# A decoder layer's scan loop: shorter prologue chain, longer ScalarE passes, and a new route for the last two pairs of states

## The chip, the cores and the metric

The kernel runs on the 8 cores of one Trainium2 chip. Each core computes 128 tokens of the output (4 sequences of 256 tokens, two cores to a sequence), with no exchange between cores. The metric is the device time of one execution in microseconds, that of the slowest core. Before the change the median of three runs is 82.88 us (82.79 to 83.21).

The engines have the profile's names: PE (TensorE, the matmuls), PEld (its weight loads), DVE (VectorE), ACT (ScalarE), POOL (GpSimd), SP (SyncE, which issues most DMAs).

## What is computed

The layer is a state-space block (Mamba), a cross attention and a feed-forward block with quantized weights and activations, each added to its input and normalized:

```python
x = _layernorm(x + _L0_attn_ref(x, Win, Wconv, bconv, Wx, Wdt, bdt, Wout, A_log, D))
x = _layernorm(x + _L0_xattn_ref(x, ctx_1024, Wq, bq, Wk, bk))
x = _layernorm(x + _L0_ffn_ref(x, W1, W2))

# in _L0_attn_ref (DI = 512 channels, N = 16 states, R = 128)
dA = exp(A * dt);  dBu = dt * Bm * hs
h = dA_t * h + dBu_t              # for every token, channel and state
y = einsum('bdn,bn->bd', h, C_t)
y = (y + hs * D) * silu(gate)
out = einsum('bdl,hd->blh', y, Wout)

# in _L0_ffn_ref: weights as round(w / mean|w|) clipped to -1, 0, 1; activations as 8 bit numbers
h = silu(_bitlinear(x, W1));  return _bitlinear(h, W2)
```

## The kernel before

All is laid out with channels on the 128 partitions: the 512 channels are four chunks. A core takes 256 tokens into the scan (its own 128 and the 128 before them, as a start for the states).

**Prologue.** Input projections (`proj`), the convolution of 4 taps (`first_tap` on ACT, `earlier_taps` on DVE; chunk 3's earlier taps on POOL), `silu`, then the projections to dt, B and C. B and C come out as rows `bc_rows`; they are stored to memory and loaded back broadcast over all partitions, as `Cb` (C's rows) and `Bb` (two rows of B), by DMAs that SP issues at L296 to L304.

**The loop.** Two states of one chunk are a pair; 4 chunks of 8 pairs are 32 steps. For each step:

- ACT makes the decays, two activations of 255 columns (`decays`, L734), up to 12 steps ahead (`DECAY_RING`);
- PE makes the input terms, uT times a diagonal of B, in a bank of PSUM (`input_terms`, L463), at most 4 such steps ahead (`RING`). For the eighth pair of every chunk POOL makes them instead, from `u` and `Bb`, into `ub` in SBUF (L883);
- DVE runs the scan over 512 columns (`scan_states`, L1050);
- POOL multiplies the own tokens' states by C's rows (`apply_c`, `hc`, L895);
- PE transposes both products and sums them in the chunk's bank `y` (`sum_y`, L483), 4 slots behind (`LAG_Y`).

When a chunk's 8 pairs are summed, DVE multiplies by the gate (`apply_gate`, `z`, L1058), PE transposes (`z_transpose`, L512), ACT copies with a factor of a half (`read_z`, `zT`, L740), and PE multiplies by Wout (`add_z`; for the last chunk `acc_last_z`, L531).

**Other work in the loop.** The attention (`query_key`, `read_qk`, `energy`, `exp_energy`, `att_transpose`) and the weights of the feed-forward block (mean of |w| by `abs_w1`, `abs_w2`, `sum_weights`, `weight_mean`; then `scale_weights` and `sign_weights` on ACT) are put between the steps. Every engine's program is written out in order: a slot `s` runs from 0 to 35, and the tables `PE_AT`, `ACT_AT`, `POOL_AT` and `DVE_AT` say in which slot an engine does which other piece of work. Semaphores alone join the engines; an engine that waits holds up all that stands behind it in its own program.

**The tail.** After the last chunk comes the second norm (`second_norm`, from L1076), quantization, the two products of the feed-forward block and the last norm. ACT loads a table of functions after the last `read_z` and takes the signs of w2 there.

Of the kernel before, what the change touches and what calls it, by code (L numbers as in the profile page):

```python
# [101 lines left out]
def decoder_layer(nc, xT_d, win_d, vec_d, ident_d, wx_d, wing_d, wbc_d, wdt_d, ctxT_d, wqk_d, wnat_d, woutT_d,  # L102
                  w1_d, w2_d, c_d, b_d, out_d):
    with ExitStack() as ctx:
# [210 lines left out]
        def _(pe):  # L315
# [75 lines left out]
            def dt_proj(part):  # L391
                lo, hi = DT_PARTS[part]
                name = f"dt{part}"
                if part == 0:
# [2 lines left out]
                for c in range(lo, hi):
                    mm = nc.tensor.matmul(bank(name)[:, (c - lo) * T:(c - lo + 1) * T], wdt[:, c * P:(c + 1) * P],
                                          dtin[:, :], start=True, stop=True, skip_group_check=True)
                mm.then_inc(full(name), 1)  # L400
# [125 lines left out]
            def acc_last_z():  # L526
# [102 lines left out]
        def _(act):  # L629
# [600 lines left out]
```

## Time and profile before

| | before |
|---|---|
| median of 3 runs | 82.88 us (82.79 to 83.21) |
| profiled execution, its own time | 82.95 us |
| its span on the slowest core (core 3) | 81.2 us |
| spans of the 8 cores | 78.3 to 81.2 us |
| busy: PE / DVE / ACT / POOL on core 3 | 86% / 76% / 73% / 56% of the span |

The span runs from the first to the last instruction of the slowest core; 1.75 us of the execution's time lie outside it. The rows further down are of core 3, in us from the span's start. An engine's rows overlap a little: an instruction's time reaches some 0.1 us (on PE 0.16 us) into the next one's, so what an instruction costs its engine is the distance from its start to the next start.

### The profile page before, as it was taken

What the parts mean: (1) busy time and instruction counts of PE and PEld (TensorE: products, weight loads), DVE (VectorE), ACT (ScalarE), POOL (GpSimd) and SP (SyncE); (2) the same over time, 40 slices, a digit from 0 to 9 for tenths busy, and PEclk for the clock granted to TensorE, in tenths of its full rate; (3) what the DMA queues carried; (4) which work ended last, traced back from release to release, by engine and by line L of the source; (5) the groups of instructions that cost most, each with busy time, mean ns of one, the idle gap of its engine ahead of it and who ended that gap; (6) DMA issues with size and microseconds to landing.
All of it is one profiled execution on the core that took longest, in us unless ns stands there. A gap on an engine that the chain in (4) does not pass through costs nothing.

```text
span 81.2 us, 1231 instructions; the slowest of 8 cores (78.3 to 81.2 us)
## 1 busy us (share of the span) xinstructions
PE 70.2 (86%) x387; PEld 55.6 (69%) x387; DVE 61.7 (76%) x101; ACT 59.2 (73%) x128; POOL 45.0 (56%) x69
## 2 busy tenths in 40 slices
PE   4999499979998949999999999999999779698700
PEld 4977299858766828899898899988897454243400
DVE  1003584597899999999999999999999629649370
ACT  4247646579999909699999999999992089363630
POOL 3010896049958799646949589996698304000000
PEclk9999999999999999999999999999999999999999
DMA  1767999300999992000000000000000000000001
GB/s 5 237 179 143 297 304 326 145 9 0 88 290 274 379 384 85 0 4 0 0 0 4 8 0 0 0 0 0 0 0 0 0 8 0 0 0 0 0 0 65
DMA packets 3210, 6.56 MB, mean 81 GB/s; under 512 B 498, under 2 KB 1924, under 8 KB 2948
## 3 DMA queue, kind: packets, MB, share of 16 engines
q1 hardware_dynamic: 3060, 6.35, 27.0%
q10 hardware_dynamic: 144, 0.13, 0.5%
q8 instruction: 3, 0.05, 0.2%
q14 instruction: 3, 0.02, 0.1%
HBM read 6.34 MB, written 0.14 MB: 80 GB/s over the span
## 4 chain that ended last, share of the span: by engine, by line
ACT 33%; DMA 21%; PE 17%; DVE 15%; issue 5%; SPq 4%; POOL 2%; DVEq 0%; ACTq 0%
ACT decay L734 17%; DMA Bb<-b_rows 11%; DMA win<-in_win 8%; DVE h L1050 4%; ACT w2f L712 3%; ACT w1q L721 3%; SPq L279 3%; ACT w1f L712 2%; PE bank L351 2%; PE bank L463 2%; PE bank L361 2%; DMA c_rows<-bc_rows 2%; PE bank L483 2%; DVE hmax L1101 2%; POOL ub L883 2%
## 5 line engine op out<-in xcount | busy, mean ns | idle before, releaser
L1050 DVE TENSOR_TENSOR_SCAN h<-decay,bank 128x512 f32<-128x512 f32 x28 | 32.5, 1202 | 0.9 <-PE bank L463 0.7
L895 POOL TENSOR_TENSOR hc<-h,Cb 128x256 f32<-128x256 f32 x31 | 25.2, 826 | 7.8 <-DVE h L1050 6.6
L463 PE MATMUL bank<-diag_B,uT 128*128 128x256 f32 x112 | 28.6, 382 | 0.5 <-DVE uT L1016 0.5
L734 ACT ACTIVATE decay<-dt,negA 128x255 f32<-128x255 f32 x64 | 27.8, 501 | 0.0
L463 PEld LDWEIGHTS bank<-diag_B,uT 128*128 128x128 f32 x112 | 19.5, 190 | 2.5 <-DVE uT L1016 0.8
L483 PE MATMUL bank<-ident,hc 128*128 128x128 f32 x64 | 12.1, 277 | 1.7 <-POOL hc L895 1.5
L483 PEld LDWEIGHTS bank<-ident,hc 128*128 128x128 f32 x64 | 8.3, 141 | 4.8 <-POOL hc L895 2.3
L869 POOL TENSOR_TENSOR diag_B<-ident,bc 128x512 f32<-128x512 f32 x6 | 6.2, 1056 | 3.8 <-DVE diag_B L994 3.8
L492 PE MATMUL bank<-w1q,identb 128*128 128x512 bf16 x27 | 6.2, 379 | 0.0
L1050 DVE TENSOR_TENSOR_SCAN h<-decay,ub 128x512 f32<-128x512 f32 x4 | 5.9, 1482 | 0.0
L333 PE MATMUL bank<-xT,win 128*128 128x256 f32 x16 | 4.8, 450 | 1.2 <-DMA win<-in_win 1.1
L883 POOL TENSOR_TENSOR ub<-u,Bb 128x512 f32<-128x512 f32 x4 | 5.1, 1274 | 0.6 <-DMA Bb<-b_rows 0.6
L957 DVE SCALAR_TENSOR_TENSOR conv<-bank,vec,conv 128x255 f32<-128x255 f32 (+2 forms) x9 | 4.3, 481 | 1.3 <-ACT conv L641 0.9
L333 PEld LDWEIGHTS bank<-xT,win 128*128 128x128 f32 x16 | 3.3, 226 | 2.6 <-DMA win<-in_win 1.8
L320 PE MATMUL bank<-ones 128*128 128x128 f32 x16 | 3.8, 431 | 1.2 <-DVE ones L949 1.2
L492 PEld LDWEIGHTS bank<-w1q,identb 128*128 128x128 bf16 x27 | 2.6, 98 | 3.1
L320 PEld LDWEIGHTS bank<-ones 128*128 128x128 f32 x16 | 3.5, 330 | 1.2 <-DVE ones L949 1.2
L703 ACT ACTIVATE w2q<-w2f 128x512 bf16<-128x512 f32 x4 | 2.5, 620 | 1.9 <-DMA w2f<-in_w 1.9
L740 ACT ACTIVATE zT<-bank 128x128 f32<-128x128 f32 x4 | 1.1, 272 | 3.3 <-PE bank L512 3.3
L951 DVE TENSOR_SCALAR negA<-negA 128x64 f32<-128x64 f32 x1 | 0.2, 196 | 4.3 <-ACT negA L772 4.3
L911 POOL TENSOR_TENSOR std<-vareps,phalf 128x1 f32<-128x1 f32 x1 | 0.6, 568 | 4.5 <-DVE vareps L1082 4.5
L712 ACT ACTIVATE w2f<-w2f,winv 128x512 f32<-128x512 f32 x4 | 2.9, 729 | 0.0
(136 smaller groups left out, 110.7 us busy)
## 6 DMA issues: line engine op xcount, KB each, us to landing
w1f<-in_w SPq DMA_DIRECT2D x1, 1024.0 KB, 10.0
w2f<-in_w SPq DMA_DIRECT2D x1, 1024.0 KB, 11.1
Cb<-c_rows SPq DMA_DIRECT2D x1, 768.0 KB, 7.6
wing<-in_wing SPq DMA_DIRECT2D x1, 512.0 KB, 10.8
win<-in_win SPq DMA_DIRECT2D x3, 128.0 KB, 5.0
woutT<-in_woutT SPq DMA_DIRECT2D x1, 384.0 KB, 9.9
xT<-in_xT SPq DMA_DIRECT2D x1, 256.0 KB, 4.0
wx<-in_wx SPq DMA_DIRECT2D x1, 256.0 KB, 7.0
```

Of the source, the lines that this page charges most:

```text
L320: nc.tensor.matmul(bank("bc")[:, 0:P], ones[:, 0:P], ones[:, 0:P], start=True, stop=True)
L333: mm = nc.tensor.matmul(bank(name)[:, 0:T], win[:, c, k, :], xT[:, k, :], start=(k == 0), stop=(k == HK - 1))
L463: mm = nc.tensor.matmul(inputs(step).rearrange("p (j t) -> p j t", j=2)[:, :, half * M:(half + 1) * M], uT[:, c, half, :], diag_B[:, half, ...
L483: mm = nc.tensor.matmul(bank(f"y{c}")[:, 0:P], hc[:, step % HC_RING, j, :], ident[:, :], is_transpose=True, start=False, stop=(n + j == N ...
L492: nc.tensor.matmul(bank("q2T1"), identb[:, :], w1q[:, 0, 0:512], start=True, stop=True)
L712: nc.scalar.activation(w, w, ACT.Copy, scale=winv[:, which:which + 1], bias=ROUND).then_inc(wscaled_ready[which], 1)
L734: a = nc.scalar.activation(decay[:, step % DECAY_RING, j, 1:T], dt[:, c, 1:T], ACT.Exp, scale=negA[:, i:i + 1])
L869: nc.gpsimd.tensor_tensor(diag_B[:, :, n, :], ident[:, :].unsqueeze(1).unsqueeze(1).to_broadcast([P, 2, 2, P]), bc[:, :, n].unsqueeze(3).t ...
L883: nc.gpsimd.tensor_tensor(ub[:, turn % 2, :, :], u[:, c, :].unsqueeze(1).to_broadcast([P, 2, T]), Bb[:, POOL_PAIRS.index(n // 2), :, :], A ...
L895: nc.gpsimd.tensor_tensor(hc[:, step % HC_RING, :, :], h[:, step % H_RING, :, M:T], Cb[:, n:n + 2, :], ALU.mult).then_inc(hc_ready, 1)
L957: return nc.vector.scalar_tensor_tensor(out=conv[:, c, j:T], in0=bank(f"proj{c}")[:, 0:T - j], scalar=vec[:, V_CONV + c * K + K - 1 - j:V_ ...
L1050: nc.vector.tensor_tensor_scan(h[:, step % H_RING, :, :].rearrange("p j t -> p (j t)"), decay[:, step % DECAY_RING, :, :].rearrange("p j t ...
```

## The change

1. Prologue: on ACT, `first_tap(1)` goes ahead of `silu(0)`; the copy of `bc_rows` goes from ACT to DVE; the dt projections of chunks 2 and 3, which shared a bank and a signal, get a bank and a signal each. On DVE the cast of the identity goes behind the taps.
2. ACT's passes over w1 and w2: 2 of 1024 columns in place of 4 of 512. w1's mean is formed at slot 5, not 12, and ACT scales w1 at slots 9 and 10. Half of w2's scaling goes behind the loop. `read_qk` goes from DVE to ACT.
3. On DVE, `u` of chunks 2 and 3 goes from slots 7 and 8 to 4 and 5. On POOL, the input terms of the last step go from slot 28 to 25.
4. Chunk 3's last two pairs (steps 30 and 31; `LATE = 2`) no longer pass through `y`. The gate of chunk 3 is transposed in slot 9 (`gate_transpose`, `read_gT`), POOL multiplies C's last four rows by it (`gated_rows`, `Cg`, slot 22), and the states of these pairs are multiplied by `Cg`. Step 30's products are added in the bank of `zT3`, step 31's are added on DVE (`late`) and multiplied by Wout by themselves. `z` of chunk 3 covers the first six pairs and goes to slot 31, ahead of the last scan.
5. POOL's small `wback` waits for the last scan.

The core of the diff (the tables of slots are cut to one line):

```diff
-PE_AT = {"vG": STEPS + 1, "v": STEPS + 2, "gate": 3, "uT": {3: 1, 10: 2}, "qk": 8, "wsum1": 11, ...
+PE_AT = {"gate": 3, "uT": {3: 1, 8: 2}, "wsum1": 4, "g2T": 9, "qk": 9, "energy": 14, "wsum2": 15, ...
...
             def sum_y(step):
                 c, n = chunk(step)
-                if step < STEPS - 1:
-                    pe.wait_ge(hc_ready, step + 1)
-                else:
-                    pe.wait_ge(last_hc_ready, 1)
+                pe.wait_ge(hc_ready, step + 1)
+                last = N - 1 if step < STEPS - PAIRS else N - 1 - 2 * LATE
...
+            def last_z_transpose():
+
+                pe.wait_ge(hc_ready, STEPS - LATE + 1)
+                wait_free(pe, f"zT{DC - 1}")
+                for j in range(2):
+                    nc.tensor.matmul(bank(f"zT{DC - 1}")[:, 0:P], ident[:, :], hc[:, (STEPS - LATE) % HC_RING, j, :],
+                                     start=(j == 0), stop=False, skip_group_check=True)
+                wait_read(pe, f"y{DC - 1}")
+                nc.tensor.matmul(bank(f"zT{DC - 1}")[:, 0:P], z[:, DC - 1, :], ident[:, :], is_transpose=True, start=False,
+                                 stop=True, skip_group_check=True).then_inc(full(f"zT{DC - 1}"), 1)
...
                 for a in (1, 0):
-                    nc.tensor.matmul(bank(f"acc{a}")[:, 0:H], zT[:, DC - 1, :], wout2[:, a, :], start=False, stop=True,
+                    nc.tensor.matmul(bank(f"acc{a}")[:, 0:H], zT[:, DC - 1, :], wout2[:, a, :], start=False, stop=False,
+                                     skip_group_check=True)
+                pe.wait_ge(late_ready, 1)
+                for a in (1, 0):
+                    nc.tensor.matmul(bank(f"acc{a}")[:, 0:H], late[:, :], wout2[:, a, :], start=False, stop=True,
                                      skip_group_check=True).then_inc(acc_ready, 1)
...
             first_tap(0)
             read_proj3()
+            first_tap(1)
             silu(0)
-            first_tap(1)
...
+            def gated_rows():
+
+                wait_read(pool, "g2T")
+                nc.gpsimd.tensor_tensor(Cg[:, :, :], Cb[:, N - 2 * LATE:N, :],
+                                        g2T[:, :].unsqueeze(1).to_broadcast([P, 2 * LATE, M]), ALU.mult).then_inc(Cg_ready, 1)
...
             def step_of_w1():
 
+                pool.wait_ge(h_ready, STEPS)
                 pool.wait_ge(winv_ready, 1)
...
             def apply_gate(c):
-                dve.wait_ge(y_summed, PAIRS * (c + 1))
+                dve.wait_ge(y_summed, PAIRS * (c + 1) - (LATE if c == DC - 1 else 0))
...
             def last_apply_c():
...
-                nc.vector.tensor_tensor(hc[:, (STEPS - 1) % HC_RING, :, :], h[:, (STEPS - 1) % H_RING, :, M:T], Cb[:, n:n + 2, :],
+                dve.wait_ge(Cg_ready, 1)
+                slot = (STEPS - 1) % HC_RING
+                nc.vector.tensor_tensor(hc[:, slot, :, :], h[:, (STEPS - 1) % H_RING, :, M:T], Cg[:, 2:4, :],
                                         ALU.mult).then_inc(last_hc_ready, 1)
+                dve.wait_ge(last_hc_ready, 1)
+                nc.vector.tensor_tensor(late[:, :], hc[:, slot, 0, :], hc[:, slot, 1, :], ALU.add).then_inc(late_ready, 1)
```

What that moves is seen best in the order of the instructions. DVE around slots 4 to 13, before (`h` is a scan, `u` is dt times hs, `wmean` and `winv` are w1's mean and its inverse, `g` the gate, `z` chunk 0's product with it):

```order
L1050 SCALAR_TENSOR_TENSOR h<-decay,bank 128x512 x5
L981 SCALAR_TENSOR_TENSOR g<-gth,bank 128x512
L1050 SCALAR_TENSOR_TENSOR h<-decay,bank 128x512
L1012 TENSOR_TENSOR u<-dt,hs 128x256
L1050 SCALAR_TENSOR_TENSOR h<-decay,ub 128x512
L1012 TENSOR_TENSOR u<-dt,hs 128x256
L1050 SCALAR_TENSOR_TENSOR h<-decay,bank 128x512
L999 TENSOR_SCALAR qk<-bank,vec 128x256
L1000 TENSOR_SCALAR qk<-bank,vec 128x256
L1050 SCALAR_TENSOR_TENSOR h<-decay,bank 128x512 x3
L1032 TENSOR_SCALAR wmean<-bank 128x1
L1034 RECIPROCAL winv<-wmean 128x1
```

And the same stretch of DVE's program now:

```order
L1097 SCALAR_TENSOR_TENSOR h<-decay,bank 128x512 x3
L1059 TENSOR_TENSOR u<-dt,hs 128x256
L1097 SCALAR_TENSOR_TENSOR h<-decay,bank 128x512
L1079 TENSOR_SCALAR wmean<-bank 128x1
L1081 RECIPROCAL winv<-wmean 128x1
L1059 TENSOR_TENSOR u<-dt,hs 128x256
L1097 SCALAR_TENSOR_TENSOR h<-decay,bank 128x512
L1030 SCALAR_TENSOR_TENSOR g<-gth,bank 128x512
L1097 SCALAR_TENSOR_TENSOR h<-decay,bank 128x512
L1097 SCALAR_TENSOR_TENSOR h<-decay,ub 128x512
L1097 SCALAR_TENSOR_TENSOR h<-decay,bank 128x512 x4
L1106 TENSOR_TENSOR z<-bank,g 128x128
```

Both `u` and w1's mean now stand ahead of the first scan that reads `ub`, and the two `qk` are gone from DVE.

DVE at the loop's end, before, with what each instruction waits for (the scan from `ub` is the last of the 32):

```order
L1063 TENSOR_TENSOR vT<-xT,bank 128x256 [waits bank6_full]
L1050 SCALAR_TENSOR_TENSOR h<-decay,ub 128x512 [waits hc_ready,decay_ready,ub_ready]
L1071 TENSOR_TENSOR hc<-h,Cb 128x256 [waits y_summed,h_ready]
L1058 TENSOR_TENSOR z<-bank,g 128x128 [waits y_summed]
L1076 BN_STATS stats<-bank 128x6 [waits acc_ready]
```

And now:

```order
L1114 TENSOR_TENSOR vT<-xT,bank 128x256 [waits bank6_full]
L1108 SCALAR_TENSOR_TENSOR z<-bank,g 128x128 [waits y_summed]
L1097 SCALAR_TENSOR_TENSOR h<-decay,ub 128x512 [waits hc_ready,decay_ready,ub_ready]
L1123 TENSOR_TENSOR hc<-h,Cg 128x256 [waits Cg_ready,y_summed,h_ready]
L1126 TENSOR_TENSOR late<-hc 128x128 [waits last_hc_ready]
L1130 BN_STATS stats<-bank 128x6 [waits acc_ready]
```

`z` of the last chunk now stands ahead of the last scan, which it can hold up, and `late` behind it.

PE at the loop's end, before (`hc` with `ident` are the sums of steps 28 to 31; `wnat` and `vT` belong to the attention):

```order
L433 MATMUL bank<-G,wnat 128x256
L483 MATMUL bank<-ident,hc 128x128 [waits hc_ready]
L483 MATMUL bank<-ident,hc 128x128
L483 MATMUL bank<-ident,hc 128x128 [waits hc_ready]
L483 MATMUL bank<-ident,hc 128x128
L499 MATMUL bank<-G,vT 128x256 [waits bank6_read]
L499 MATMUL bank<-G,vT 128x256
L483 MATMUL bank<-ident,hc 128x128 [waits hc_ready]
...
L483 MATMUL bank<-ident,hc 128x128 [waits last_hc_ready]
L483 MATMUL bank<-ident,hc 128x128
L512 MATMUL bank<-ident,z 128x128 [waits bank7_read,bank4_read]
L531 MATMUL bank<-wout,zT 128x256 [waits bank7_read,ld_woutT3]
```

And now:

```order
L436 MATMUL bank<-G,wnat 128x256
L485 MATMUL bank<-ident,hc 128x128 [waits hc_ready]
L485 MATMUL bank<-ident,hc 128x128
L485 MATMUL bank<-ident,hc 128x128 [waits hc_ready]
L485 MATMUL bank<-ident,hc 128x128
L501 MATMUL bank<-G,vT 128x256 [waits bank6_read]
L501 MATMUL bank<-G,vT 128x256
L526 MATMUL bank<-hc,ident 128x128 [waits bank7_read,hc_ready]
...
L529 MATMUL bank<-ident,z 128x128 [waits bank4_read]
...
L549 MATMUL bank<-wout,zT 128x256 [waits bank7_read,ld_woutT3]
L549 MATMUL bank<-wout,zT 128x256
L553 MATMUL bank<-wout,late 128x256 [waits late_ready]
```

No sum into `y` waits for the last scan any more; what waits for it is the pair of products of `late`, behind those of `zT`.

## Rows read from the trace of the kernel before

**Rows 1.** Busy time: PE, PEld, DVE, ACT, POOL; clock; DMA share; GB/s; 30.09 to 62.00.

```profile
30.09:62.00 31.91, 31.91 (x197) 28.14 (x197) 31.64 (x39) 30.27 (x74) 25.34 (x31) 1.00 0.03 10
```

**Rows 2.** Timeline of PE (start, length, instructions merged [idle before, releaser]).

```profile
30.09 0.44 PE L483 MATMUL bank<-ident,hc 128*128 128x128 f32 x2 [1.22 <-POOL hc L895]
34.92 0.95 PE L444 MATMUL bank<-wsum,mean_of 128*128 128x1 f32 x8
35.73 0.68 PE L463 MATMUL bank<-diag_B,uT 128*128 128x256 f32 x2
...
61.35 0.65 PE L483 MATMUL bank<-ident,hc 128*128 128x128 f32 x4
```

**Rows 3.** Timeline of POOL around the first input terms from `Bb`.

```profile
28.09 1.27 POOL L883 TENSOR_TENSOR ub<-u,Bb 128x512 f32<-128x512 f32 x1 [0.57 <-DMA Bb<-b_rows]
...
30.87 1.64 POOL L895 TENSOR_TENSOR hc<-h,Cb 128x256 f32<-128x256 f32 x1
```

**Rows 4.** Timeline of DVE from the first scan out of `ub` on.

```profile
30.24 1.74 DVE L1050 TENSOR_TENSOR_SCAN h<-decay,ub 128x512 f32<-128x512 f32 x1
31.91 0.89 DVE L1012 TENSOR_TENSOR u<-dt,hs 128x256 f32<-128x256 f32 x1
32.72 1.21 DVE L1050 TENSOR_TENSOR_SCAN h<-decay,bank 128x512 f32<-128x512 f32 x1
33.84 0.45 DVE L999 TENSOR_SCALAR qk<-bank,vec 128x256 f32<-128x256 f32 x1
...
34.61 1.20 DVE L1050 TENSOR_TENSOR_SCAN h<-decay,bank 128x512 f32<-128x512 f32 x1
```

**Rows 5.** Timeline of ACT from the dt projections to the decays, and the first scan.

```profile
16.21 0.34 ACT L681 COPY bc_rows<-bank 32x256 f32<-32x256 f32 x1
...
17.35 0.84 ACT L669 ACTIVATE dt<-bank,vec 128x256 f32<-128x256 f32 x2 [0.39 <-PE bank L398]
...
19.51 1.30 ACT L734 ACTIVATE decay<-dt,negA 128x255 f32<-128x255 f32 x3
...
20.50 1.22 DVE L1050 TENSOR_TENSOR_SCAN h<-decay,bank 128x512 f32<-128x512 f32 x1 [0.72 <-PE bank L463]
```

**Rows 6.** Timeline of PE at the last input projection.

```profile
9.83 1.13 PE L333 MATMUL bank<-xT,win 128*128 128x256 f32 x4 [1.12 <-DMA win<-in_win]
```

**Rows 7.** Timeline of ACT at a pass over w1 and the decays behind it.

```profile
38.94 0.71 ACT L712 ACTIVATE w1f<-w1f,winv 128x512 f32<-128x512 f32 x1
39.55 0.90 ACT L734 ACTIVATE decay<-dt,negA 128x255 f32<-128x255 f32 x2
```

**Rows 8.** The chain that ended last, at the loop's end (start, length, what).

```profile
61.59 0.39 DVE vT L1063
61.98 1.58 DVE h L1050
...
63.58 0.44 DVE hc L1071
...
64.06 0.45 PE bank L483 x2
...
64.54 0.30 DVE z L1058
...
65.25 0.29 ACT zT L740
...
65.67 0.68 PE bank L531 x2
...
66.38 0.43 DVE stats L1076
```

**Rows 9.** Timeline of POOL during the last scan.

```profile
61.75 0.72 POOL L895 TENSOR_TENSOR hc<-h,Cb 128x256 f32<-128x256 f32 x1 [0.24 <-DVE h L1050]
62.56 0.98 POOL L907 TENSOR_SCALAR wback<-wmean 128x1 f32<-128x1 f32 x1
```

**Rows 10.** Timeline of ACT at the first read of the feed-forward block.

```profile
70.30 0.37 ACT L744 COPY qT<-bank 128x256 bf16<-128x256 bf16 x1 [0.90 <-PE bank L539]
```

More of the change, by code:

```diff
@@ L66 @@
     ["bc", "y0", "y2", "acc0"],
-    ["dt0", "gate", "energy", "vT", "acc1"],
-    ["dt2", "uT1", "qk", "wsum1", "wsum2", "zT0", "attT", "zT1", "zT2", "wg", "zT3", "qT", "down"],
+    ["dt0", "dt3", "gate", "g2T", "energy", "vT", "acc1"],
+    ["dt2", "uT1", "wsum1", "qk", "wsum2", "zT0", "attT", "zT1", "zT2", "wg", "zT3", "qT", "down"],
 ]
@@ L170, in decoder_layer @@
         z = sb("z", [P, DC, P])
+        g2T = sb("g2T", [P, M])
+        Cg = sb("Cg", [P, 4, M])
+        late = sb("late", [P, M])
         zT = sb("zT", [P, DC, M])
-        wsum = sb("wsum", [P, 2 * PIECES])
+        wsum = sb("wsum", [P, sum(ABS_PIECES)])
         wmean = sb("wmean", [P, 2])
@@ L262, in wait_dt, with piece @@
         def wait_dt(eng, c):
-            wait_read(eng, f"dt{min(c, 2)}")
-        def piece(tile, i):
-            size = tile.shape[1] // PIECES
+            wait_read(eng, f"dt{c}")
+        def piece(tile, i, pieces=PIECES):
+            size = tile.shape[1] // pieces
             return slice(i * size, (i + 1) * size)
@@ L389, in energy, with dt_proj @@
                 mm.then_inc(full("energy"), 1)
[L391 to L394, printed above, removed]
+            def dt_proj(c):
+                name = f"dt{c}"
+                if c == 0:
                     pe.wait_ge(ld["wdt"], 16)
                     wait_read(pe, "xdt")
[L397 to L400, printed above, removed]
+                wait_free(pe, name)
+                nc.tensor.matmul(bank(name)[:, 0:T], wdt[:, c * P:(c + 1) * P], dtin[:, :], start=True, stop=True,
+                                 skip_group_check=True).then_inc(full(name), 1)
             def u_transpose(part):
-                lo, hi = DT_PARTS[part]
+                lo, hi = UT_PARTS[part]
                 name = f"uT{part}"
@@ L581, in _ @@
             bc_transpose()
-            dt_proj(1)
-            dt_proj(2)
+            for c in range(1, DC):
+                dt_proj(c)
             u_transpose(0)
@@ L663, in gate_tanh, with softplus @@
                 nc.scalar.activation(gth[:, :], bank("gate"), ACT.Tanh, scale=0.5).then_inc(gtanh_ready, 1)
-            def softplus(part):
-                lo, hi = DT_PARTS[part]
-                wait_full(act, f"dt{part}")
-                for c in range(lo, hi):
-                    a = nc.scalar.activation(dt[:, c, :], bank(f"dt{part}")[:, (c - lo) * T:(c - lo + 1) * T], ACT.Softplus,
-                                             bias=vec[:, V_BDT + c:V_BDT + c + 1])
-                a.then_inc(read(f"dt{part}"), 1)
+            def softplus(c):
+                wait_full(act, f"dt{c}")
+                nc.scalar.activation(dt[:, c, :], bank(f"dt{c}")[:, 0:T], ACT.Softplus,
+                                     bias=vec[:, V_BDT + c:V_BDT + c + 1]).then_inc(read(f"dt{c}"), 1)
             def read_uT(part):
-                lo, hi = DT_PARTS[part]
+                lo, hi = UT_PARTS[part]
                 wait_full(act, f"uT{part}")
@@ L782, in _ @@
             nc.scalar.preload_act_table_set("softplus")
-            softplus(0)
-            read_bcT()
-            softplus(1)
-            softplus(2)
+            for c in range(DC):
+                softplus(c)
             nc.scalar.preload_act_table_set("exp_and_others")
@@ L1149, in _ @@
             read_uT0()
-            for i in range(PIECES - 1):
+            for i in range(ABS_PIECES[0] - 1):
                 abs_w1(i)
```

111 lines of the change are left out of this document (69 added, 42 removed).

## The prediction

> **What bounds the kernel now.** I read the busy times by stretch first. Between 30.09 and 62.00 us PE is busy for all of 31.91 us, DVE for 31.64, ACT for 30.27 and POOL for 25.34 [rows 1]: in the loop two engines have no gap left, and a third hardly any. So what counts is which engines lose work, not which waits go.
>
> Then I asked what starts that stretch. PE stood still for 1.22 us until 30.09, released by POOL [rows 2]. POOL had waited for the DMA of `Bb`, which ended at 28.02, then made step 7's input terms, and only then went on with `hc` [rows 3]. On this core PE's stretch therefore hangs on a DMA, and an earlier start of the scans doesn't move it.
>
> On DVE a scan takes 1.12 us from start to start (32.72 to 33.84) [rows 4]. Ahead of 30.24 DVE runs from its first scan at 20.50. That row names PE as releaser [rows 5], but PE had its first input terms long before, and step 0's two decays end at about 20.4 (three that start at 19.51 take 1.30): ACT's decays release it.
>
> Last I read the chain at the loop's end. From the end of the last scan (63.56) to the second norm's first instruction (66.38) are 2.82 us of steps that wait for each other: product, sum, gate, transposition, copy, product with Wout [rows 8].
>
> One more thing shows in the rows. The scans that read `ub` and the products `u`, which take both operands from SBUF, run longer than their work while POOL multiplies: the scan 1.74 us, `u` 0.89 [rows 4], and POOL's `hc` 1.64 beside them [rows 3] where it takes 0.72 alone [rows 9]. The last scan starts at 61.90 and ends at 63.55; POOL's `hc` ends at 62.47, and what is left, 1.08 us, is a plain scan. They take turns.
>
> **The change part by part.** Sums are against the profiled execution, 82.95 us, a span of 81.2 and 1.75 around it; the median is 0.07 lower.
>
> *Start.* On ACT the copy of 0.28 us goes (16.21 to the next start, at 16.49), and the third and fourth softplus no longer wait for one signal at 17.35; the third can run before it. The decays then start one softplus earlier, 0.38 us (0.84 for two, less 0.46). DVE takes the copy into its idle time ahead of `u`. `first_tap(1)` ahead of `silu(0)` is worth nothing here: the last input projection waits for `win` until 9.83 [rows 6], and the chain goes through it. On a core where `win` lands sooner it may be worth up to the 0.4 that a `silu` takes; I take 0. The DMAs of C and B are issued as before, so `Bb` lands as before.
>
> *PE from 30.09 on.* w1's mean (8 passes, 0.81 us, 34.92 to 35.73 [rows 2]) moves to slot 4, into the 1.22 us for which PE stands still. Of w2's mean half goes, 0.40. The gate's transposition adds 0.11, one pass of the size of a sum's. That is 1.10 us less, and PE has no other gap: the sum of step 29, the last of 61.35 to 62.00 [rows 2], ends at 60.9.
>
> *DVE.* The two `qk` go, 0.77 us (33.84 to 34.61) [rows 4]. Both `u` and w1's mean only move ahead of the stall; `u` between 0 and 0.4 us cheaper where POOL is quiet, and step 23's scan up to 0.6 dearer where POOL is now busier; I take 0 for both. With the start's 0.37 DVE is 1.14 ahead: `vT`, whose end was 61.98, ends at 60.84. Then `z` of chunk 3, now ahead of the last scan, waits for the sum of step 29 (60.9) and takes 0.30: the last scan starts at 61.25. Behind that wait only this one scan of the loop is queued on DVE, but everything after the loop hangs on it. On POOL, `wback`'s new wait has only the second norm's roots behind it, which come 4 us later. The other pieces that change slots (`energy`, the row sums, the attention's transposition, chunks 0 to 2 of `zT`) cost their engines what they did, and their readers stand a slot or more behind them: 0.
>
> *The last scan.* It took 1.58 on the chain because it met `hc` of step 30. That `hc` starts when scan 30 ends and takes 0.72 [rows 9], and `vT` and `z` now stand in between with 0.69 and a short wait; `wback` now waits for the scan's end. So 1.12; at worst 1.58. End at 62.37, 1.19 earlier.
>
> *Behind it.* DVE's way: product 0.44, `late` as long as `z` (0.30, bounds 0.2 and 0.44 from the two products in rows 8), gaps 0.06: ready at 63.2. PE's way: from 60.9 the two products of `vT`, 0.87 us (four passes, as L531's, whose first half is 0.68 with its latency), then step 30's two adds 0.44 and the transposition 0.11 to 62.35, latency 0.16, ACT's copy 0.29, zT's products 0.87, the first `late` product 0.43 and latency 0.16: 64.3. PE's way is the longer. The norm starts at about 64.3 instead of 66.38, 2.1 us earlier. By DVE's way alone it would be 63.2 and 0.7, 63.9: 2.4.
>
> *ACT.* A pass of 512 columns costs 0.61 us (38.94 to 39.55), a pair of decays 0.80 (0.90 less the 0.10 that reaches into the next) [rows 7], so one of 255 columns 0.40: 257 columns more cost 0.21, and a pass of 1024 by this slope 1.03. Four passes of 512 (2.44) become 2.06 three times in the loop (w2's absolute values, w1's scaling and signs), and w2's scaling leaves 1.03 of 2.44 in it: 2.5 us less; `qk` adds 0.8 (two of decay size) and the gate's copy 0.2. ACT gains, and was not the bound. Behind the loop it has 3.1 us of passes where it had 2.44; it waited 0.90 for its next work [rows 10], so 0.2 is left at worst, and zT's earlier copy adds 0.4.
>
> The Trainium skill's page "ScalarE: Activation LUTs", section "Rules for kernel authors", says that adds and multiplications belong on VectorE, not on ScalarE, which speaks against moving `qk`. The row puts the two on DVE at 0.77, and my figure for ACT is 0.8. By the page it would be a loss where ACT is the bound, 0.8 us back; by rows 1 DVE has 0.27 us of gaps and ACT 1.6, so it is a gain of 0.77.
>
> *Sum.* 82.95 - 2.1 = 80.85; less 0.07 for the median, **80.8 us**.
>
> **The rivals.**
>
> *Only the tail gains (81.8).* Some engine keeps the loop's pace, and step 31's scan ends at 63.5 as before. Behind it 2.82 becomes about 1.5 (DVE's way), with `z`'s 0.30 in front: 1.0 to 1.1 less. For it: all four engines are near full in rows 1. Against: PE, DVE and ACT all lose work there.
>
> *More (80.2).* `Bb` lands earlier too, on cores where the prologue gains its 0.4, and `u` is cheaper. For it: the slowest core is the one with the late `win`. Against: of eight cores one will have a late DMA again.
>
> *ACT holds the loop (81.6).* If long passes save nothing (2.44 each) and `qk` and the gate's copy cost 1.0, ACT gains only the half of w2's scaling that moves out (1.2), and its decays pace the last steps as `qk` pushes them: 0.8 back. Against: the slope from rows 7. The page on ScalarE named above would have it so.
>
> *Slower (83.3): POOL is late, and `z` holds the last scan.* In slots 19 to 26 POOL has eight `hc` (0.72), two `ub` and the new `Cg` (1.27 each, `Cg` priced by `ub`, same columns), 9.6 us and two small diagonals, in 8 scans of 1.12, 9.0. A `hc` held up by a scan costs 0.92 more. The sums stand 4 slots behind, 3.4 us less the 0.8 of a `hc`: 2.6 us of room, of which I count 2.2 used. If `Cg` and two more `hc` are held up, POOL is 2.9 us later, 2.5 beyond the room, and through the sum of step 29 this goes to `z`, the last scan and the end one for one: 80.8 + 2.5. It is slower than before from 2.6 us of added lateness on. Against: POOL has 6.6 us free in rows 1 to catch up.
>
> The Trainium skill's page "SBUF — State Buffer" tells of the pair of ports that VectorE and GpSimd share: whoever starts first holds it for the whole instruction, and the other fully blocks. Rows 3, 4 and 9 agree (`hc` 1.64, the scan 1.74). By that rule `wback`, now released by the same signal as DVE's last products, could block `late` for its own length; the row's 0.98 is a bound, of which 0.5 is hidden since PE's way is longer; by the rule the sum would be up to 0.5 higher, 81.3.
>
> **How the numbers follow.** The likeliest case has 0.68, with a range of its own from 80.3 to 81.4 (the 2.4 of DVE's way, and 0.5 for the last scan still held up). Only the tail 0.14, more 0.09, ACT 0.03, slower 0.04, nothing at all 0.02. The range from 79.9 to 81.9 leaves out less than 2 in 10. A change of under 0.5%, 0.4 us, cannot be told from none; faster than that has 0.94, within it 0.02, slower 0.04.
>
> **What would show it.** Right: ACT's first decay 0.4 us earlier; PE's stretch still starts behind POOL at `Bb`'s landing, with w1's mean ahead of it; no `qk` on DVE; `z` of chunk 3 waiting briefly for PE just ahead of the last scan; that scan at about 1.1 us; PE's products of zT ending last, not `late`. Wrong: a wait of DVE on w1's mean at slot 5 (it stands behind the first sum and so behind C's DMA), PE waiting for `hc` from slot 24 on, a wait of PE for the gate's copy ahead of `energy`, or the last scan still at 1.6.

## The result

The changed kernel takes 80.56 us (median of 4 runs, 80.24 to 81.71) against 83.04 us for the kernel before on the same chip: a ratio of 0.970, 95% interval 0.964 to 0.975. On another chip the unaltered kernel gave 0.969 (0.961 to 0.977). Some executions were disturbed on one die; the ratios and the ranges in the table of experiments leave those out.

The profiled execution took 80.54 us, a span of 78.7 on its slowest core. The chain of waits of that core (start, length, what), which had ended in [rows 8] before:

```profile
17.71 10.03 DMA Bb<-b_rows
27.81 1.28 POOL ub L918
29.09 0.70 POOL hc L935
29.83 0.44 PE bank L485 x2
...
60.10 0.44 PE bank L485 x4
60.54 0.87 PE bank L501 x4
61.40 0.44 PE bank L526 x4
61.85 0.11 PE bank L529
61.96 0.45 PE bank L508 x4
62.40 1.10 PE bank L549 x4
63.50 0.45 PE bank L553 x2
...
63.97 0.43 DVE stats L1130
```

After `Bb`'s landing and two instructions of POOL, this core's chain stays on PE from 29.83 until the second norm at 63.97, which had begun at 66.38 [rows 8]. PE's stretch starts 0.26 us earlier than before (30.09, [rows 2]). From there to the end of step 29's sum it is 30.7 us (29.83 to 60.54) where it was 31.91 (30.09 to 62.00). Busy time in a stretch of nearly the same length, 29.83 to 61.70 us, as [rows 1]:

```profile
29.83:61.70 31.87, 31.87 (x195) 28.01 (x196) 30.50 (x34) 26.43 (x63) 25.68 (x32) 1.00 0.02 5
```

PE still has no gap; DVE has 1.4 us of them, ACT now 5.4 (1.6 before). DVE's timeline at the start of that stretch, which answers [rows 4]:

```profile
24.15 0.59 DVE L1059 TENSOR_TENSOR u<-dt,hs 128x256 f32<-128x256 f32 x1
...
26.14 0.72 DVE L1059 TENSOR_TENSOR u<-dt,hs 128x256 f32<-128x256 f32 x1
...
29.63 1.22 DVE L1097 TENSOR_TENSOR_SCAN h<-decay,ub 128x512 f32<-128x512 f32 x1
30.77 2.30 DVE L1097 TENSOR_TENSOR_SCAN h<-decay,bank 128x512 f32<-128x512 f32 x2
33.74 1.22 DVE L1097 TENSOR_TENSOR_SCAN h<-decay,bank 128x512 f32<-128x512 f32 x1 [0.68 <-PE bank L467]
```

`u` stands ahead of the stall, the scan out of `ub` takes 1.22 instead of 1.74, no `qk` follows; then DVE waits 0.68 for PE's terms. At the loop's end, as [rows 8]:

```profile
59.55 0.40 DVE L1114 TENSOR_TENSOR vT<-xT,bank 128x256 f32<-128x256 f32 x1
60.57 0.29 DVE L1108 SCALAR_TENSOR_TENSOR z<-bank,g 128x128 f32<-128x128 f32 x1 [0.63 <-PE bank L485]
60.78 1.21 DVE L1097 TENSOR_TENSOR_SCAN h<-decay,ub 128x512 f32<-128x512 f32 x1
62.03 0.42 DVE L1123 TENSOR_TENSOR hc<-h,Cg 128x256 f32<-128x256 f32 x1
62.49 0.29 DVE L1126 TENSOR_TENSOR late<-hc 128x128 f32<-128x128 f32 x1
63.97 0.43 DVE L1130 BATCH_NORM_STATS2 stats<-bank 128x6 f32<-128x256 f32 x1 [1.19 <-PE bank L553]
```

`z` holds the last scan for 0.63 us, on every core within 0.01. The scan takes 1.21, and `late` is ready at 62.78, 0.72 us ahead of PE's piece of it in the chain (63.50).

**All eight cores.** One core doesn't tell what is typical, so I cut DVE's timeline of each core at four points: the first decay, the start of step 8's scan, the end of `vT`, the norm's start. Medians over the eight cores, us:

| kernel | first decay | to scan 8 | to vT's end | to the norm | norm starts |
|---|---|---|---|---|---|
| before | 18.93 | 12.78 | 29.07 | 4.40 | 65.31 |
| changed | 17.78 | 12.66 | 28.38 | 4.03 | 63.02 |
| changed, again | 17.87 | 12.52 | 28.38 | 4.03 | 62.91 |

A second reading sorts out who paces. Before, on six of eight cores the norm starts 38.29 to 38.32 us after POOL's start of `ub`, though its distance from the first decay goes from 46.1 to 46.9; on the other two, where the rows of B and C land early and POOL had last waited for DVE, it is 45.6 after the decay. So six cores were timed from POOL's `ub`. Only on two of them (the one of [rows 3] is one) did `Bb`'s landing release it. On the other four `Bb` had landed 0.3 to 0.7 earlier, and POOL came from two `hc` that had waited for C's rows (core 0 of the kernel before):

```profile
25.57 1.42 POOL L895 TENSOR_TENSOR hc<-h,Cb 128x256 f32<-128x256 f32 x2 [0.51 <-DMA Cb<-c_rows]
26.95 1.28 POOL L883 TENSOR_TENSOR ub<-u,Bb 128x512 f32<-128x512 f32 x1
```

Now DVE on seven cores has no wait of over 0.1 us from its first scan to chunk 3's `z`, while PE stands still on each of them between scan 6 and that `z`, for 0.18 to 0.72 at the longest. The norm starts 44.8 to 45.4 after the first decay on these cores, but 36.27 to 36.29 after the end of the second of the two `u` that were moved. That `u` takes 0.55 to 1.04, against 0.39 or 0.40 where POOL is quiet, since it meets POOL's `hc` or `ub` (core 4, DVE and POOL):

```profile
25.75 1.04 DVE L1059 TENSOR_TENSOR u<-dt,hs 128x256 f32<-128x256 f32 x1
```

```profile
25.23 1.27 POOL L918 TENSOR_TENSOR ub<-u,Bb 128x512 f32<-128x512 f32 x1 [0.31 <-DMA Bb<-b_rows]
```

So seven cores are paced by DVE, and what is left of the tie to POOL, and so to the DMAs, is the meeting of these `u` with POOL. Only the core shown above, where `Bb` landed latest, is timed from `ub` through PE (36.16).

### The profile page after: what moved, and what is told of

It is laid out like the page before. It is cut to its first block, busy times and chain, and to the rows that moved or that the text cites. A ratio compares the mean times of both kernels' runs of the same rounds, so it can differ in the third digit from the quotient of the medians.

```text
span 78.7 us, 1225 instructions; the slowest of 8 cores (76.9 to 78.7 us)
## 1 busy us (share of the span) xinstructions
PE 69.4 (88%) x387; PEld 55.5 (71%) x388; DVE 60.5 (77%) x101; ACT 58.2 (74%) x118; POOL 44.4 (56%) x70
## 4 chain that ended last, share of the span: by engine, by line
PE 52%; DMA 23%; DVE 12%; SPq 4%; POOL 3%; issue 2%; ACT 2%; DVEq 0%; ACTq 0%
PE bank L467 22%; DMA Bb<-b_rows 13%; DMA wx<-in_wx 8%; PE bank L485 8%; SPq L284 3%; PE bank L356 3%; PE bank L366 2%; DMA c_rows<-bc_rows 2%; PE bank L539 2%; DVE hmax L1155 2%; POOL ub L918 2%; PE bank L549 1%; PE bank L586 1%; PE bank L426 1%; PE bank L436 1%
## 5 line engine op out<-in xcount | busy, mean ns | idle before, releaser
L935 POOL TENSOR_TENSOR hc<-h,Cb 128x256 f32<-128x256 f32 x30 | 23.1, 793 | 6.0 <-DVE h L1097 3.7
L485 PE MATMUL bank<-ident,hc 128*128 128x128 f32 x60 | 11.3, 276 | 1.5 <-POOL hc L935 1.4
L485 PEld LDWEIGHTS bank<-ident,hc 128*128 128x128 f32 x60 | 7.8, 141 | 4.6 <-POOL hc L935 2.7
L338 PE MATMUL bank<-xT,win 128*128 128x256 f32 x16 | 4.3, 402 | 0.0
L691 ACT ACTIVATE dt<-bank,vec 128x256 f32<-128x256 f32 x4 | 1.8, 475 | 1.8 <-PE bank L402 1.8
L356 PE MATMUL bank<-hs,wx 128*128 128x256 f32 x8 | 2.4, 403 | 0.6 <-DMA wx<-in_wx 0.6
L1155 DVE TENSOR_REDUCE hmax<-g 128x1 f32<-128x512 f32 x2 | 1.3, 680 | 1.8 <-ACT g L775 1.8
```

Of the source, the lines that this page charges most:

```text
L338: mm = nc.tensor.matmul(bank(name)[:, 0:T], win[:, c, k, :], xT[:, k, :], start=(k == 0), stop=(k == HK - 1))
L356: mm = nc.tensor.matmul(bank("xdt")[:, 0:T], wx[:, ORDER[i], :], hs[:, ORDER[i], :], start=(i == 0), stop=(i == DC - 1))
L935: nc.gpsimd.tensor_tensor(hc[:, step % HC_RING, :, :], h[:, step % H_RING, :, M:T], factor, ALU.mult).then_inc(hc_ready, 1)
```

## The experiments

Twelve runs, each of several executions beside the kernel before; all edits are to the changed kernel, and g1 has none.

| run | us | ratio (95%) |
|---|---|---|
| e1 prologue undone | 80.56 to 81.18 | 0.977 (0.972 to 0.983) |
| e2 tail undone | 80.22 to 80.59 | 0.971 (0.966 to 0.976) |
| e3 w1's mean late | 82.68 to 83.61 | 1.003 (0.999 to 1.007) |
| e4 qk on DVE | 80.71 to 81.66 | 0.982 (0.976 to 0.988) |
| f1 passes of 512 | 81.17 to 81.79 | 0.980 (0.976 to 0.984) |
| f2 w2's sum three times | 81.22 to 82.22 | 0.983 (0.978 to 0.988) |
| f3 w1's sum behind step 8 | 81.35 to 81.75 | 0.982 (0.977 to 0.987) |
| f4 u late | 80.85 to 81.66 | 0.978 (0.974 to 0.983) |
| g1 unaltered | 80.01 to 80.36 | 0.969 (0.961 to 0.977) |
| g2 taps and cast undone | 80.41 to 81.05 | 0.976 (0.972 to 0.981) |
| g3 rows of B off the sums | 80.29 to 81.16 | 0.978 (0.971 to 0.984) |
| g4 fewer waits | 80.10 to 81.00 | 0.975 (0.969 to 0.981) |

A hundredth of the ratio is 0.83 us. The intervals are some 0.4 us to either side, so where two kernels' intervals overlap I go by their traces.

**The prologue (e1, g2).** e1 undoes all of it: dt by parts, the copy on ScalarE, the taps, the cast.

> The changed kernel with the whole prologue as before: silu(0) ahead of first_tap(1), the cast of the identity ahead of the taps, the copy of bc_rows on ACT, one signal for the dt projections of chunks 2 and 3. Theory P (my prediction: the slowest core is paced by PE from the landing of Bb on, and the prologue moves neither win nor Bb there): 80.6 to 80.7 us, no more than 0.1 above the changed kernel's 80.56. Rival S (the trace of the changed kernel has the last silu of the prologue about 0.9 us earlier on a typical core, 12.2 us instead of 13.15, and the copy of bc_rows that Bb hangs on with it): 81.4 to 81.6 us, and bc_rows copied at about 16.0 us on a typical core instead of 15.1.

> The changed kernel with two of the prologue's edits undone alone: the second tap's pass on ScalarE stands behind the first silu again, and the 16-bit copy of the identity ahead of the taps on VectorE. Undoing the whole prologue had cost 0.45 to 0.6 us. Theory T (the order of the taps is what shortens the prologue, on the slow core too): 80.9 to 81.2 us, with ScalarE's last silu 0.5 us or more later. Theory B (the bank of its own for the first step's dt and the copy of the rows on VectorE do it): 80.4 to 80.7 us.

```diff
             read_proj3()
+            silu(0)
             first_tap(1)
-            silu(0)
             first_tap(2)
...
+            dve.wait_ge(ld["ident"], 16)
+            nc.vector.tensor_copy(identb[:, :], ident[:, :])
             earlier_taps(0)
             earlier_taps(1)
             earlier_taps(2)
-            dve.wait_ge(ld["ident"], 16)
-            nc.vector.tensor_copy(identb[:, :], ident[:, :])
```

Both parts are e1's too, whose other parts are the reverse of the change's, among them:

```diff
-            for c in range(DC):
-                softplus(c)
+            softplus(0)
+            read_bcT()
+            softplus(1)
+            softplus(2)
```

ACT's timeline on the slowest core of each, before and changed, from the first softplus on; it answers [rows 5]:

```profile
15.84 0.47 ACT L669 ACTIVATE dt<-bank,vec 128x256 f32<-128x256 f32 x1 [0.97 <-PE bank L398]
```

```profile
14.79 0.47 ACT L691 ACTIVATE dt<-bank,vec 128x256 f32<-128x256 f32 x1 [1.58 <-PE bank L402]
...
18.09 1.30 ACT L758 ACTIVATE decay<-dt,negA 128x255 f32<-128x255 f32 x3
```

Undone, both cost time, e1 0.6 us and g2 0.55 by the ratios. The first decay's median is at 18.65 in e1, 18.45 in g2, 17.87 in the unaltered kernel beside g2. ACT of core 4, first in g2, then unaltered:

```profile
11.26 0.72 ACT L674 ACTIVATE hs<-conv 128x256 f32<-128x256 f32 x2 [0.72 <-DVE conv L1006]
12.68 0.42 ACT L674 ACTIVATE hs<-conv 128x256 f32<-128x256 f32 x1 [0.70 <-DVE conv L1006]
```

```profile
10.61 0.42 ACT L674 ACTIVATE hs<-conv 128x256 f32<-128x256 f32 x1 [0.71 <-DVE conv L1006]
11.92 0.72 ACT L674 ACTIVATE hs<-conv 128x256 f32<-128x256 f32 x2 [0.89 <-POOL conv L887]
```

The last `silu` ends at 13.10 and at 12.64. So the taps and the cast carry most of the prologue's gain, not only on cores with early inputs. Of the two it is the order of the taps: in both traces DVE's first tap starts 0.59 to 0.61 us after ACT's first pass on all eight cores, so in g2 the cast ahead of it held nothing up (before, it did on core 4, where its DMA landed late: 1.01). Of e1's theories neither fits: its median of 81.01 lies above P's range and below S's, and `bc_rows` is copied at 15.36 in the median, against 14.70 in the changed kernel. In g2 the median, 80.75, lies between T and B, and T's later `silu` is there (13.03 against 12.33 in the median).

**The tail (e2).** Chunk 3's last two pairs go through the sums as before, and `z` stands behind the last scan.

```diff
-                if 0 <= s - LAG_Y < STEPS - LATE:
+                if 0 <= s - LAG_Y < STEPS:
...
-                    last_z_transpose()
...
+            z_transpose(DC - 1)
...
-                dve.wait_ge(last_hc_ready, 1)
-                nc.vector.tensor_tensor(late[:, :], hc[:, slot, 0, :], hc[:, slot, 1, :], ALU.add).then_inc(late_ready, 1)
```

> The changed kernel without the new route of the last two pairs: all sums of chunk 3 go into y, then gate, transposition, copy and Wout as before; no gate transposition and no Cg. Theory P (as predicted: the chain behind the last scan is 2.82 us instead of about 2.0, while the last scan itself starts up to 0.8 us earlier because z no longer stands ahead of it): between 80.9 and 81.3 us, and 2.8 us from the last scan's end to the second norm. Rival T (the chain's own steps were the gain: 1.3 us and nothing given back ahead of the last scan): 81.8 us.

It is as fast as the changed kernel, which neither theory had. DVE of its slowest core:

```profile
58.70 0.39 DVE L1069 TENSOR_TENSOR vT<-xT,bank 128x256 f32<-128x256 f32 x1
59.01 1.65 DVE L1056 TENSOR_TENSOR_SCAN h<-decay,ub 128x512 f32<-128x512 f32 x1
60.69 0.42 DVE L1078 TENSOR_TENSOR hc<-h,Cb 128x256 f32<-128x256 f32 x1
61.64 0.29 DVE L1064 TENSOR_TENSOR z<-bank,g 128x128 f32<-128x128 f32 x1 [0.53 <-PE bank L488]
63.48 0.43 DVE L1083 BATCH_NORM_STATS2 stats<-bank 128x6 f32<-128x256 f32 x1 [1.55 <-PE bank L536]
```

From `vT`'s end to the norm it is 4.39 to 4.41 on all cores, 0.38 more than with the new route. That is less than the runs can resolve, so a gain of this size is shown by the traces and not by the time. The old route loses 0.44 in the long scan, 0.53 and 1.55 in waits; the new one loses 0.63 ahead of the scan and 1.19 behind it, because `z` and the products must pass through PE, which has no gap.

**qk (e4).**

```diff
-                if s == ACT_AT["qk"]:
-                    read_qk()
...
+                if s == 10:
+                    read_qk()
```

> The changed kernel with read_qk back on DVE, at slot 10. Theory P (PE paces the loop; in the trace of the changed kernel DVE waits 0.67 us for PE just there, and 0.6 ahead of the last z): 80.6 us, at most 0.1 more. Rival D (DVE paces the loop, as the prediction's sum had it with 0.77 us for these two instructions): 81.3 us.

Slower by 0.012 of the ratio, 1.0 us give or take 0.7: D's time. In the traces scan 8 to `vT`'s end takes 29.14 to 29.17 on all eight cores, where it took 28.36 to 28.40 on all but the one timed through PE. These 0.78 are what the two instructions cost DVE before (0.77, [rows 4]). DVE has nothing to hide them behind.

**ScalarE's passes (f1).**

```diff
-ABS_PIECES = (4, 2)
-PIECES = 2
+ABS_PIECES = (4, 4)
+PIECES = 4
```

> The changed kernel with ScalarE's passes over w1 and w2 again as two of 512 columns each, in the same slots: the same work, four more instructions for each kind of pass, about 0.2 us more apiece by the rows of before (0.71 us for 512 columns against 1.0 for 1024). Theory L (ScalarE has a lead over the scans and the longer passes are worth nothing): 80.3 to 80.8 us. Theory A (ScalarE holds the loop, the longer passes are what shortened it): 81.2 to 81.8 us, with scans waiting for decays in slots 10 to 24.

Theory A's time. The norm starts 45.84 to 45.90 us after the first decay on all eight cores, where the unaltered kernel's medians are 45.15 and 44.92: one engine paces them all. ACT of core 0, and DVE:

```profile
46.98 1.35 ACT L736 ACTIVATE w2f<-w2f,winv 128x512 f32<-128x512 f32 x2
48.21 2.12 ACT L758 ACTIVATE decay<-dt,negA 128x255 f32<-128x255 f32 x5
```

```profile
46.58 2.30 DVE L1101 TENSOR_TENSOR_SCAN h<-decay,bank 128x512 f32<-128x512 f32 x2
49.23 1.23 DVE L1101 TENSOR_TENSOR_SCAN h<-decay,ub 128x512 f32<-128x512 f32 x1 [0.34 <-issue]
```

Step 23's second decay ends at 49.14, and its scan starts 0.09 later, after a wait of 0.32 to 0.35 on all eight cores. With the long passes (core 4) the decay ended at 47.99, 0.96 ahead of its scan. So ACT is no bound, but without the longer passes it would be.

**PE's sums (e3, f2, f3).** e3 was to show w1's sum behind the landing, at slot 11, and moved `qk`'s read on ACT to slot 10.

```diff
-PE_AT = {"gate": 3, "uT": {3: 1, 8: 2}, "wsum1": 4, "g2T": 9, "qk": 9, "energy": 14, "wsum2": 15, "zT": {19: 0, 25: 1, 28: 2},
+PE_AT = {"gate": 3, "uT": {3: 1, 8: 2}, "wsum1": 11, "g2T": 9, "qk": 9, "energy": 14, "wsum2": 15, "zT": {19: 0, 25: 1, 28: 2},
...
-ACT_AT = {"uT": {4: 1, 12: 2}, "gate": 5, "qk": 12, "ex": 18, "zT": {21: 0, 27: 1, 29: 2}, "g2T": 14, "attT": 25,
+ACT_AT = {"uT": {4: 1, 12: 2}, "gate": 5, "qk": 10, "ex": 18, "zT": {21: 0, 27: 1, 29: 2}, "g2T": 14, "attT": 25,
```

> The changed kernel with w1's sum on PE back at slot 11, its mean on DVE at slot 12, ACT's scaling of w1 at slots 15 and 16 and its signs at 17 and 20 (and ACT's read of qk at slot 10, so that the bank is free). Theory P (8 passes go back into PE's gapless stretch): 81.3 us, 0.8 more than the changed kernel, on cores where Bb lands late. Rival D (DVE paces the loop, where the mean costs the same in any slot): 80.6 us.

It failed as a test. In order, ACT came to `qk` long before PE had made it, and its lead went (ACT and DVE of the slowest core):

```profile
32.77 0.47 ACT L717 ACTIVATE qk<-bank,vec 128x256 f32<-128x256 f32 x1 [4.58 <-PE bank L384]
```

```profile
46.75 0.17 DVE L1073 RECIPROCAL srec<-ssum 128x2 f32<-128x2 f32 x1 [1.46 <-ACT ex L703]
```

It cost all that the change gains, but by ACT. f3 repeats it without that, f2 adds PE time alone.

```diff
-PE_AT = {"gate": 3, "uT": {3: 1, 8: 2}, "wsum1": 4, "g2T": 9, "qk": 9, "energy": 14, "wsum2": 15, "zT": {19: 0, 25: 1, 28: 2},
+PE_AT = {"gate": 3, "uT": {3: 1, 8: 2}, "wsum1": 8, "g2T": 10, "qk": 9, "energy": 14, "wsum2": 15, "zT": {19: 0, 25: 1, 28: 2},
...
-          "w2_abs": {11: 0, 13: 1}, "scale": ({9: 0, 10: 1}, {22: 0}), "sign": {15: 0, 19: 1}}
+          "w2_abs": {11: 0, 13: 1}, "scale": ({15: 0, 16: 1}, {22: 0}), "sign": {19: 0, 21: 1}}
```

f3's third move is w1's mean on DVE, from slot 5 to 9. And f2:

```diff
-                for at in range(lo, hi):
+                for _ in range(1 if i == 0 else 3):
+                    for at in range(lo, hi):
```

> The changed kernel with w1's sum on TensorE in the slot behind step 8, that is behind the wait for the rows of B and not ahead of it; w1's mean on VectorE at step 9, and ScalarE's passes over w1 at steps 15 to 21, where they wait for nothing. TensorE's 0.81 us then stand in its stretch behind the landing. Theory P (TensorE paces that stretch; moving the sum ahead of it was the largest term of the sum): 81.1 to 81.5 us. Theory D (VectorE paces it): 80.3 to 80.8 us.

> The changed kernel with w2's sum on TensorE made three times over in the slot behind state step 15: TensorE gets about 0.9 us more in the middle of its stretch and nothing else changes. Theory P (TensorE paces the steps from the landing of the rows of B on): 81.2 to 81.6 us. Theory D (VectorE's chain of scans paces them, TensorE has slack): 80.4 to 80.8 us. In between if TensorE has part of that slack.

Both came near theory P's time, 1.0 and 1.1 us dearer by the ratios. In the traces the norm's distance from `ub`, 36.16 on the changed kernel's latest core, is 36.95 or 36.96 on three cores of f3 and 36.82 or 36.83 on three of f2; on three others of f2 the norm starts 45.55 to 45.60 after the first decay, 0.4 to 0.7 later than the unaltered medians. In f3 the sum stands in PE's stretch, behind the stall (core 4):

```profile
28.81 0.44 PE L485 MATMUL bank<-ident,hc 128*128 128x128 f32 x2 [0.62 <-POOL hc L935]
...
29.52 0.95 PE L448 MATMUL bank<-wsum,mean_of 128*128 128x1 f32 x8
```

**u (f4).**

```diff
-PE_AT = {"gate": 3, "uT": {3: 1, 8: 2}, "wsum1": 4, "g2T": 9, "qk": 9, "energy": 14, "wsum2": 15, "zT": {19: 0, 25: 1, 28: 2},
+PE_AT = {"gate": 3, "uT": {3: 1, 10: 2}, "wsum1": 4, "g2T": 9, "qk": 9, "energy": 14, "wsum2": 15, "zT": {19: 0, 25: 1, 28: 2},
...
-DVE_AT = {"w1_abs": {1: 3}, "u": {4: 2, 5: 3}, "w1_mean": 5, "g2": 6, "z": {12: 0, 20: 1, 27: 2, 31: 3}, "energy": 15,
+DVE_AT = {"w1_abs": {1: 3}, "u": {7: 2, 8: 3}, "w1_mean": 5, "g2": 6, "z": {12: 0, 20: 1, 27: 2, 31: 3}, "energy": 15,
```

> The changed kernel with u of chunks 2 and 3 back behind steps 7 and 8 on VectorE, and the transposition that reads it on TensorE at step 10. Theory U (beside GpSimd's multiplications u costs 0.2 us more apiece, and the products of steps 7 and 8 come later): 80.8 to 81.3 us. Theory N (VectorE does the same work in either place, and u at steps 4 and 5 only fills time lost anyway to the wait for the rows of B): 80.3 to 80.7 us.

Theory U, by 0.7 us of the ratio and 0.4 to 0.5 in the segment from the first decay to scan 8 (13.03 against 12.66 and 12.52). On five cores the norm is again at a nearly fixed distance from `ub`'s start, 37.27 to 37.43. A part of the cost is another: DVE waits 0.22 to 0.66 for PE's terms or a decay between 25 and 27 us on all eight cores, which it does not with `u` in that place. The scan out of `ub` meets POOL's product (core 5):

```profile
29.48 0.50 DVE L1059 TENSOR_TENSOR u<-dt,hs 128x256 f32<-128x256 f32 x1
29.90 1.75 DVE L1097 TENSOR_TENSOR_SCAN h<-decay,ub 128x512 f32<-128x512 f32 x1
```

**Trying to go further (g1 to g4).**

g1 has no edit. g3, with `qk` on PE in slot 7 instead of 9:

```diff
-POOL_AT = {"ub": {4: 7, 12: 15, 20: 23, 25: 31}, "Cg": 22, "ssum": 19}
+POOL_AT = {"ub": {5: 7, 12: 15, 20: 23, 25: 31}, "Cg": 22, "ssum": 19}
```

g4 beyond that, with no piece of w1's mean left in slot 1 and ACT's reads moved to match:

```diff
-POOL_AT = {"ub": {4: 7, 12: 15, 20: 23, 25: 31}, "Cg": 22, "ssum": 19}
+POOL_AT = {"ub": {5: 7, 12: 15, 17: 23, 25: 31}, "Cg": 22, "ssum": 19}
...
-          "add_z": {22: 0, 27: 1, 30: 2}, "attT": 23, "wg": 31, "vG": STEPS + 1, "v": STEPS + 2}
+          "add_z": {22: 0, 27: 1, 30: 2}, "attT": 23, "wg": 26, "vG": STEPS + 1, "v": STEPS + 2}
```

> The changed kernel again, unaltered, as the measure for the three beside it on the same chip: 80.2 to 81.0 us, a ratio to the kernel before of 0.965 to 0.978.

> The changed kernel with GpSimd's multiplication by the rows of B for step 7 one step later, behind the product by the rows of C of step 4, and TensorE's products of q and k two slots earlier. Theory S (TensorE's stall behind the landing of the rows of B, 1.42 us on the slowest core, still sets the slowest core's end): 79.7 to 80.2 us. Theory D (VectorE's chain would be the bound there at once): 80.3 to 80.7 us, no change.

> As the run before it, and three more moves: all four pieces of w1's mean ahead of the first scan on VectorE (0.36 us lost there to a wait), GpSimd's multiplication for step 23 three slots earlier, so that scan 23 doesn't share with GpSimd (1.75 against 1.2 us), and TensorE's product of w by the attention rows (0.87 us) five slots earlier, out of the way of the sum that the last chunk's z waits for. Theory S (VectorE's waits and TensorE's end give all of that back): 79.0 to 79.8 us. Theory E (TensorE, without gaps from step 24 on, ends no sooner): 80.0 to 80.5 us.

Neither beats g1. In g3 PE's stall at the landing is gone (core 3, `ub` at 27.9; the wait left is 0.33):

```profile
27.31 0.44 PE L485 MATMUL bank<-ident,hc 128*128 128x128 f32 x2 [0.33 <-POOL hc L935]
27.59 1.03 PE L384 MATMUL bank<-ctxT,wqk 128*128 128x256 f32 x4
```

and all eight cores lie at 44.7 to 45.2 after the first decay; g1's at 44.7 to 45.6. That is theory D: DVE is the bound at once. Its profiled execution is late (81.01 us) since one core's first decay came at 19.55 (g1's latest: 18.18), ahead of anything the edit touches; why two further executions were above 81 us stays open. g4 removed what it meant to (scan 23 takes 1.20; `z` of chunk 3 no longer waits), but the wait moved to `z` of chunk 2 (core 4):

```profile
53.62 0.29 DVE L1107 TENSOR_TENSOR z<-bank,g 128x128 f32<-128x128 f32 x1 [0.94 <-PE bank L485]
...
58.90 0.29 DVE L1109 SCALAR_TENSOR_TENSOR z<-bank,g 128x128 f32<-128x128 f32 x1
```

PE, full in that part of the loop, makes the sums no sooner: theory E.

## Why the prediction was right, and where its steps were not

The total came out near, 2.1 us forecast and some 2.4 measured, but by terms some of which were wrong in opposite directions.

- **PE's way on the slowest core: right.** Its stretch starts behind POOL at `Bb`'s landing, is 1.2 us shorter to the sum of step 29 (forecast 1.10), and from there to the norm takes 3.43 (60.54 to 63.97; forecast 60.9 to 64.3). f3 puts w1's sum back into the stretch and loses its 0.8 us (36.95 against 36.16 from `ub` on). One term came out by luck: I had `Bb` land as before because its DMAs were issued as before. On this core its DMA was issued 1.14 us earlier than on the slowest core before (17.71, 18.85) and landed only 0.3 earlier, since it took 10.0 us instead of 9.2; the medians of the landings over the cores are 1.1 apart.
- **qk: right.** 0.77 forecast, 0.78 in e4. The Trainium skill's page "ScalarE: Activation LUTs", section "Rules for kernel authors", would keep such adds on VectorE; here that costs 0.78 on the cores that DVE paces, since DVE is the engine without gaps.
- **The start: one half right.** From the first softplus to the first decay it is 3.30 us (14.79 to 18.09) instead of 3.67 (from 15.84 to the 19.51 of [rows 5]), 0.37 less where 0.38 was forecast. But `first_tap(1)` was put at 0 on the argument that the slowest core waits for `win`, and the cast was not priced: g2 shows about 0.55 for both, by its trace the tap's. The step failed by taking one core's DMA for the rule; on the others ACT's passes stood in the chain. The first decay comes 1.15 us earlier in the median, half of the norm's 2.3; 0.28 of it is left with the whole prologue undone (18.65 in e1), and what that comes from stays open.
- **u: mis-sized.** Bounds of 0 to 0.4, taken at 0; f4 shows 0.4 to 0.5 in the segment and 0.7 in the time, as the scan out of `ub` was also freed (1.74 to 1.22). The two `u` themselves are no cheaper: 1.30 together in the median over the cores, 1.27 before. I had read both rows [rows 4] and not seen that they bound DVE to POOL and so to the DMAs.
- **Scan 23: mis-sized the other way.** Up to 0.6 dearer, taken at 0; it takes 1.76 where it took 1.34.
- **The tail: mis-sized.** From `vT`'s end to the norm I had 0.94 less (4.40 to 3.46); it is 0.37 less, and e2 shows no difference in time. `z` was to wait 0.06 for PE and waits 0.63: DVE came 0.9 earlier than forecast, PE 0.4, and PE's way is the longer. So the gain ahead was taken back at that wait.
- **ACT: right on the bound, wrong on the worth.** ACT has a lead, and I counted its passes as 0 in the sum. f1 shows that the rest hangs on them: with short passes 0.8 to 0.9 is lost. The rival in which ACT holds the loop had 0.8 too, but as the cost of `qk` and the gate's copy, so that the figures agree is chance.
- **The faster rival: half right.** It had `Bb` land earlier and `u` cheaper. The landing's median is 1.1 earlier, but `u` is no cheaper. Against it I had that one core of eight will have a late DMA again, and core 2 did. The time, 80.56, lies between it (80.2) and the likeliest case (80.8).
- **The slower rival.** POOL is late at its place: `hc` of step 22 takes 1.65 beside scan 23, then `Cg` 1.27, and PE waits 0.15 to 0.30 for step 23's `hc` on five cores. It doesn't go through to the end on its own, and was rightly given little.
- **wback.** It did not hold DVE up: `hc` started first (62.03, `wback` 62.09) and took 0.42 as before, and `late` followed at 62.49. `wback` took 0.42 and ended 0.05 to 0.06 after `hc` on all eight cores; before, it took 0.98 and ended within 0.02 us of the last scan, which had started first. The Trainium skill's page "SBUF — State Buffer", section "SBUF: two separate sides", lets whoever starts first keep the ports; the traces agree, with POOL as the one held.

## What to carry to other kernels

When two engines have no gap, find for each the event it is timed from, by the spread over cores of the distance to the end: a constant distance names a candidate. Then look at who waits and what lengthens, as the distance alone doesn't say which of the two follows the other; here it led from a DMA to POOL's `ub`, and from the first decay to the end of one `u`. A gain on one engine stops at the other, so price an edit on every engine's way to the end, and price what an edit protects (ACT's lead) by undoing it, not by its place in the sum. A forecast near the total can still hide terms that cancel; undoing one part at a time shows them.

## What the hardware showed

- Operations of DVE with both operands in SBUF tie it to POOL's schedule, not only for the length of one meeting: scan 7 took 1.74 or 1.75 on all eight cores before and 1.19 to 1.22 on all eight now. The `u` that moved last still takes 0.55 to 1.04 instead of 0.39 or 0.40, and on seven cores the norm follows its end by 36.27 to 36.29 us.
- The price of such an operation depends on when it starts. The scan of step 23, of the same kind as scan 7, took 1.32 to 1.35 before and 1.74 to 1.76 now, and 1.23 on six cores of f1, where DVE had waited 0.3 ahead of it.
- The DMA of `Bb` landed 6.9 to 10.0 us after its issue, over the eight cores of one execution of the changed kernel. This spread of 3.1 us is larger than the whole change.
